# A perceiver layer in float32: maxima of single PSUM banks interleaved with half rounds of the projections

### Which function is being tuned?

```python
# x: (1, 128, 256); ctx: (1, 12544, 256); 16 heads of 16
def cross_attention(query_states, key_value_states, Wq, bq, Wk, bk, Wv, bv, Wo, bo):
    q = query_states @ Wq.T + bq
    k = key_value_states @ Wk.T + bk
    v = key_value_states @ Wv.T + bv
    # heads: (B, 16, S, 16); q is scaled by 0.25
    scores = einsum('bhqd,bhkd->bhqk', q, k)
    attn = softmax(scores, axis=-1)
    ctx = einsum('bhqk,bhkd->bqhd', attn, v).reshape(B, SQ, 256)
    return ctx @ Wo.T + bo

x = x + cross_attention(layernorm(x), ctx, ...)
x = x + linear_attention(layernorm(x), ...)                       # (128, 256), gated
x = x + causal_attention_and_mixture_of_experts(layernorm(x), ...)  # 8 experts, 2 taken, inner 512
```

### What does the change do?

- A unit of maxima was the same two products in both banks (four matmuls) and one reduction over 1024 columns; it is now two products in one bank and one reduction over 512 columns. A step has eight units in place of four, and each waits for the reading of the unit before the last (its own bank) in place of the last.
- In a step with a projection the products of units 4 to 7 alternate with products of the keys' or the values' projection on the other half of the contraction rows. Units 0 to 3 stay in pairs; units 2 and 3 come ahead of the first scores. The wait for the turned maxima's transfer moves from the second product of a step's first maxima to the middle of its second pair, and that for the context's low part from the second unit to the first pair.
- The steps before any scores (t < 5) have an order of their own, with single units between quarters of the projection.
- The last three steps of maxima, which have no projection, get `fill` matmuls, whose output is not used.
- The queue of transfers issues `max_rows` ahead of `keys_place` in a step that has both.
- ScalarE copies out the values up to step 5 (before: step 3); VectorE does the others as before.
- `block_max` writes its maxima straight to `bmax`, without the copy from `curmax`; the order of heads that the copy made is now made in the subtraction before the merge.
- In the steps after the last maxima, weighted values and turned parts are spread between the four groups of scores.

```diff
-UNITS = 4
+UNITS = 8
...
                 if CRING <= t + 6 < NS:
                     ctx_load(t + 6)
-                if t + 2 < NS:
-                    keys_place(t + 2)
                 for b in range(NB):
                     if t == last_step(b) + 1:
                         max_rows(b)
+                if t + 2 < NS:
+                    keys_place(t + 2)
                 if t == LAG:
                     sp.dma_start(biases[:, early:], dr["biases"][early:].partition_broadcast(P)).then_inc(S["ld_small"], 16)
...
                     keys_high(t + 2)
+                    if t + 2 <= EARLY + 2:
+                        values_out(t + 2)
                 if t + 4 < NS:
                     context_high(t + 4)
-                if t + 2 <= EARLY:
...
+            def keys_product(n, swapped, i):
+                t, (pw, pc, c) = i // 6, products[i % 6]
+                rows, cols = (top, low)[swapped], slice(t * SK, (t + 1) * SK)
+                if not swapped and i == 0:
+                    pe.wait_ge(S["kl_ready"], n)
+                if swapped and i == 0:
+                    pe.wait_ge(S["k_half"], n - EARLY + 1)
+                if swapped and i == 8:
+                    keys_placed(n - 2)
+                last = pe.matmul(k_bank[:, cols], wk[rows, pw, c, t * P:(t + 1) * P], cparts[n % 2][rows, pc, c, :],
+                                 start=not swapped and i == 0, stop=swapped and i % 6 == 5, skip_group_check=True)
+                if i == 11:
+                    last.then_inc(S["k_done" if swapped else "k_half"], 1)
+            def values_product(n, swapped, i):
+                j, (pw, pc, c) = i // 6, products[i % 6]
+                rows, cols = (low, top)[swapped], slice(j * D, (j + 1) * D)
+                if not swapped and i == 0:
+                    turned = [b for b in range(NB - 1) if last_step(b) == n - 4]
+                    if turned:
+                        pe.wait_ge(S["mt_read"], turned[0] + 1)
+                    else:
+                        pe.wait_ge(S["val_ready"], n)
+                if swapped and i == 0:
+                    pe.wait_ge(S["v_half"], n - EARLY + 1)
+                last = pe.matmul(v_bank[:, cols], cparts[n % 2][rows, pc, c, j * P:(j + 1) * P], wv[rows, pw, c, :],
+                                 start=not swapped and i == 0, stop=swapped and i % 6 == 5, skip_group_check=True)
+                if i == 11:
+                    last.then_inc(S["v_done" if swapped else "v_half"], 1)
             def project_both(n, swapped, first, end):
                 for i in range(first, end):
...
                     if swapped:
-                        if i == 0:
-                            pe.wait_ge(S["half_done"], n - EARLY + 1)
-                        if i == 8:
-                            keys_placed(n - 2)
-                        v_last, k_last = values_product(), keys_product()
+                        values_product(n, True, i)
+                        keys_product(n, True, i)
                     else:
-                        k_last, v_last = keys_product(), values_product()
-                        if i == 11:
-                            v_last.then_inc(S["half_done"], 1)
-                if swapped and end == 12:
-                    v_last.then_inc(S["v_done"], 1)
-                    k_last.then_inc(S["k_done"], 1)
-            def maxima(n, m):
+                        keys_product(n, False, i)
+                        values_product(n, False, i)
+            def max_product(n, u, i):
+                a, p, unit = u % 2, u // 2 * 2 + i, UNITS * n + u
+                if i == 0 and unit >= 2:
+                    pe.wait_ge(S["mx_read"], unit - 1)
+                rows = (top, low)[a]
+                last = pe.matmul(mx_bank[a][:, i * SK:(i + 1) * SK], qM[rows, p, :], kT[rows, n % RING, p, :],
+                                 start=True, stop=True)
+                if i == 1:
+                    last.then_inc(S["mx_done"], 1)
+            def maxima(n, u):
+                for i in range(2):
+                    max_product(n, u, i)
+            def maxima_both(n, m):
                 if m == 0 and (n == 0 or n + 2 >= NS):
                     keys_placed(n)
...
+                max_product(n, 2 * m, 0)
+                max_product(n, 2 * m + 1, 0)
+                if m == 0 and n + 3 < NS:
+                    pe.wait_ge(S["cl_ready"], n + 4)
+                for b in range(NB):
+                    if m == 1 and n == first_step(b) + LAG:
+                        pe.wait_ge(S["max_rows"], 32 * (b + 1))
+                max_product(n, 2 * m, 1)
+                max_product(n, 2 * m + 1, 1)
+            def fill(n):
+                for i in range(n):
+                    for rows, bank in ((top, k_bank), (low, v_bank)):
+                        pe.matmul(bank[:, 0:SK], ident_r[rows, :], qM[rows, 0:2, :], start=True, stop=True,
+                                  skip_group_check=True)
...
                 n = t - LAG
+                if t < LAG:
+                    maxima_both(t, 0)
+                    maxima(t, 2)
+                    maxima(t, 3)
+                    for b in range(NB - 1):
+                        if t == last_step(b) + 1:
+                            turn_max(b)
+                    project_both(t + 3, False, 0, 6)
+                    maxima(t, 4)
+                    project_both(t + 3, False, 6, 12)
+                    maxima(t, 5)
+                    project_both(t + 3, True, 0, 6)
+                    maxima(t, 6)
+                    project_both(t + 3, True, 6, 12)
+                    maxima(t, 7)
+                    continue
                 if t < NS:
-                    maxima(t, 0)
-                    if 0 <= n - 1:
+                    maxima_both(t, 0)
+                    if n >= 1:
                         weighted_values(n - 1, 0)
                         weighted_values(n - 1, 1)
                     for b in range(NB - 1):
                         if t == last_step(b) + 1:
                             turn_max(b)
-                    if 0 <= n:
-                        scores(n, 0)
-                    maxima(t, 1)
+                    maxima_both(t, 1)
+                    scores(n, 0)
                     if t + 3 < NS:
-                        project_both(t + 3, False, 0, 8)
-                    if 0 <= n:
+                        project_both(t + 3, False, 0, 4)
+                        for i in range(2):
+                            max_product(t, 4, i)
+                            values_product(t + 3, False, 4 + i)
                         scores(n, 1)
-                    maxima(t, 2)
-                    if t + 3 < NS:
-                        project_both(t + 3, False, 8, 12)
-                    if 0 <= n:
+                        for i in range(2):
+                            keys_product(t + 3, False, 4 + i)
+                            max_product(t, 5, i)
+                        project_both(t + 3, False, 6, 12)
                         scores(n, 2)
-                    if t + 3 < NS:
-                        project_both(t + 3, True, 0, 4)
-                    maxima(t, 3)
-                    if 0 <= n:
+                        for i in range(2):
+                            max_product(t, 6, i)
+                            keys_product(t + 3, True, i)
+                        for i in range(2):
+                            values_product(t + 3, True, i)
+                            max_product(t, 7, i)
+                        project_both(t + 3, True, 2, 6)
                         scores(n, 3)
-                    if t + 3 < NS:
-                        project_both(t + 3, True, 4, 12)
+                        project_both(t + 3, True, 6, 12)
+                    else:
+                        if t + 3 == NS:
+                            pe.wait_ge(S["kl_ready"], NS)
+                            pe.wait_ge(S["val_ready"], NS)
+                        fill(4)
+                        scores(n, 1)
+                        fill(2)
+                        maxima_both(t, 2)
+                        fill(2)
+                        scores(n, 2)
+                        fill(4)
+                        maxima_both(t, 3)
+                        scores(n, 3)
                     continue
...
                 if n < NS:
                     scores(n, 0)
                 if t > NS:
-                    weighted_values(n - 1, 0)
                     weighted_values(n - 1, 1)
-                for b in range(4 + 2 * (t - NS), 6 + 2 * (t - NS)):
-                    if b < NB - 1:
-                        turn_part(b)
                 if n < NS:
-                    for q in range(1, UNITS):
-                        scores(n, q)
+                    scores(n, 1)
+                    if 4 + 2 * (t - NS) < NB - 1:
+                        turn_part(4 + 2 * (t - NS))
+                    scores(n, 2)
+                    weighted_values(n, 0)
+                    scores(n, 3)
```

(74 more changed lines are left out.)

9 lines of the change are left out of this document (5 added, 4 removed).

### Where does the old version spend its time?

The page is one execution under the profiler, slowest core; times in us unless marked ns, Lnnn a source line. Parts: engine busy times, 40 slices in busy tenths (PEclk is TensorE's granted clock), DMA queues, the critical chain, the costliest instruction groups (busy, mean ns, idle before and its releaser), DMA issues.

```text
span 628.7 us, 19306 instructions
## 1 busy us (share of the span) xinstructions
PE 553.8 (88%) x8348; PEld 487.1 (77%) x8348; DVE 400.0 (64%) x591; ACT 327.9 (52%) x643; POOL 89.8 (14%) x75
## 2 busy tenths in 40 slices
PE   7777898999989899999989899998878788977797
PEld 7666797987889798888979888897756666846686
DVE  6476576776767677776757667676654202794674
ACT  3311365765666576666656756765554442024563
POOL 5631011011101111110111011010000000006000
PEclk9986699998999999999989989999887767987899
DMA  7985686885867778677758858774830004980000
GB/s 195 148 146 108 110 180 105 120 131 87 134 109 132 105 126 136 107 129 107 131 101 120 131 94 124 113 114 74 135 121 2 1 2 155 374 276 1 0 0 9
DMA packets 44628, 70.64 MB, mean 112 GB/s; under 512 B 6784, under 2 KB 15104, under 8 KB 44416
## 3 DMA queue, kind: packets, MB, share of 16 engines
q1 hardware_dynamic: 44304, 69.02, 58.8%
q10 hardware_dynamic: 240, 0.39, 0.5%
HBM read 30.53 MB, written 0.13 MB: 49 GB/s over the span
## 4 chain that ended last, share of the span: by engine, by line
PE 65%; DVE 15%; SPq 8%; DMA 7%; issue 3%; ACT 2%; POOL 0%; DVEq 0%
PE bank L686 14%; PE bank L669 12%; PE bank L608 12%; PE maxima L641 9%; DMA qmat<-maxT 7%; SPq L250 7%; DVE stepmax L1031 6%; PE bank L598 4%; PE bank L934 2%; DVE kst L1014 2%; PE maxima L918 2%; PE bank L918 1%; ACT probs L409 1%; PE bank L694 1%; SPq L263 1%
## 5 line engine op out<-in xcount | busy, mean ns | idle before, releaser
L1031 DVE TENSOR_REDUCE stepmax<-maxima 128x4 f32<-128x1024 f32 x196 | 239.8, 1224 | 143.8 <-PE maxima L641 140.3
L409 ACT ACTIVATE probs<-bank 128x512 f32<-128x512 f32 x392 | 212.8, 595 | 125.0 <-PE bank L669 125.0
L598 PE MATMUL bank<-cparts,wk 64*128 64x256 f32 x1104 | 175.5, 293 | 1.1 <-DVE kst L1014 1.1
L608 PE MATMUL bank<-wv,cparts 64*128 64x256 f32 x1104 | 174.7, 293 | 0.6 <-DVE val L1024 0.2
L598 PEld LDWEIGHTS bank<-cparts,wk 64*128 64x128 f32 x1104 | 150.8, 194 | 2.2 <-DVE kst L1014 2.2
L608 PEld LDWEIGHTS bank<-wv,cparts 64*128 64x128 f32 x1104 | 149.0, 194 | 3.7 <-PE bank L608 1.6
L669 PE MATMUL bank<-qmat,kT 64*128 64x128 f32 x1568 | 130.9, 284 | 10.8 <-ACT probs L409 10.8
L669 PEld LDWEIGHTS bank<-qmat,kT 64*128 64x128 f32 x1568 | 111.7, 196 | 25.5 <-ACT probs L409 13.5
L641 PE MATMUL maxima<-kT,qM 64*128 64x256 f32 x784 | 102.5, 331 | 27.1 <-DMA qmat<-maxT 14.6
L686 PE MATMUL bank<-probs,val 128*17 128x128 f32 x3136 | 112.8, 304 | 0.0
L323 POOL TENSOR_TENSOR cparts<-ctxT,cparts 128x512 fp32r<-128x512 f32 x49 | 62.6, 1278 | 346.9 <-ACT cparts L369 346.9
(11 more groups left out here) (205 smaller groups left out, 358.6 us busy)
## 6 DMA issues: line engine op xcount, KB each, us to landing
kT<-kst SPq DMA_DIRECT2D x291, 128.0 KB, 4.3
ctxT<-in_ctxT SPq DMA_DIRECT2D x49, 256.0 KB, 5.0
w<-in_w SPq DMA_DIRECT2D x24, 512.0 KB, 10.1
bias<-in_biases SPq DMA_DIRECT2D x1, 1024.0 KB, 6.6
kT<-kst ACTq DMA_DIRECT2D x3, 128.0 KB, 5.1
qmat<-maxT SPq DMA_DIRECT2D x24, 8.0 KB
w_xk<-in_w_xk SPq DMA_DIRECT2D x1, 256.0 KB, 2.9
w_xq<-in_w_xq SPq DMA_DIRECT2D x1, 256.0 KB, 3.5
```

The source lines that it names most:

```text
L409: act.activation(probs[k % PROBS][:, :, :], sc_bank[k % 3][:, :].rearrange("p (h q) -> p h q", q=P), ACT.Exp).then_inc(S["exp_ready"], 1)
L598: return pe.matmul(k_bank[:, cols], wk[k_rows, pw, c, t * P:(t + 1) * P], cparts[n % 2][k_rows, pc, c, :], start=begin, stop=finish, skip_ ...
L608: return pe.matmul(v_bank[:, cols], cparts[n % 2][v_rows, pc, c, t * P:(t + 1) * P], wv[v_rows, pw, c, :], start=begin, stop=finish, skip_ ...
L1031: dve.tensor_reduce(heads[:, :, 2 * m:2 * m + 2], mx[:, :].rearrange("p (a i k) -> p a i k", a=2, i=2), AX_X, ALU.max).then_inc(S["mx_read ...
```

### How fast was the old version?

| | |
|---|---|
| measured time, median of 3 | 630.51 us (624.34 to 633.16) |
| the profiled execution's own time | 630.48 us |
| its span | 628.7 us |
| mean granted TensorE clock | 0.921 |
| PE / PE weight load busy | 553.8 us (88%) / 487.1 us (77%) |
| VectorE busy | 400.0 us (64%) |
| ScalarE busy | 327.9 us (52%) |
| GpSimd busy | 89.8 us (14%) |

### Faster or slower?

Change in run time: -8.8%.

The kernel after takes 576.08 us (median; 568.49 to 576.33) against 631.84 us of the kernel before (624.34 to 635.33): a ratio of 0.9125, with a 95% interval of 0.9001 to 0.9248. The forecast was 614 us with a range of 598 to 631 us. The direction was right, and the gain was more than three times the forecast one.

What follows compares the result with a forecast made beforehand. TensorE was taken as the limit in the middle steps. From 630.5 us: 14 off (transfer wait), 4 (early steps), 4 (last steps), 6 added (VectorE), giving 614.5; predicted 614 us, range 598 to 631 us.

Steps and rivals of the forecast that it cites:

- The wait for the transfer of the turned maxima: Middle steps: TensorE's wait, once in each of 11 blocks, 14.6 us in all, would go; 14 us off.
- The last steps: Last steps, clock 0.68, ScalarE busy 11.8 of 30 us: weighted values between the scores feed ScalarE better; about 4 us off.
- The fill: Fill matmuls: they take time that is otherwise waited; no term of their own in the sum.
- VectorE's share: Later values' copy and unit 4's wait: 0.3 us in some 40 steps, 12 us lost; fewer pauses return about 6.
- The early steps: Early steps: TensorE waits up to 13.7 us for reductions; units of one bank overlap product and reduction; about 4 us off.

### Why was the prediction right in direction and wrong in size?

The main cause of the measured gain of 56 us is the one that the prediction put first, TensorE's wait for the turned maxima's transfer, but at well over its price of 14 us: with the transfers issued ahead of the keys' alone the kernel before went from 633.69 to 604.72 us, and the forty middle steps from 365.2 to 342.3 us. The second part, which the prediction priced at almost nothing, is the new order of the last steps, behind the last maxima, where TensorE's weighted values now stand in halves between the scores. That order alone, put into the kernel before, took their stretch from 53.3 to 34.3 us and the kernel from 631.13 to 615.23 us. Point by point:

**The wait for the transfer of the turned maxima, forecast at 14 us off: right mechanism, too small.** The prediction priced the wait at its own 14.6 us. It vanished, and with it went 22.9 us of the middle steps. The wait also costs what comes after it. In four of ten blocks the granted clock fell behind it: after a wait of 1.54 us it was 0.67 for 4 us, the 64 products of weighted values took 3.29 in place of 1.94 us, and the next interval took 9.85 in place of 8.25 us. The Trainium skill, "TensorE: Matmul & The Clock Gate", section "HAM oscillation — how this bites in real kernels", tells of a kernel whose transfer waits send TensorE back to the lower clock each time. This trace agrees in those four blocks, with 3.29 against 1.94 us, and not in the other six, where the clock stayed at 1.00. The prediction named two reasons why the wait would go, the transfers issued ahead of the keys' and the wait placed later. Either is enough: with the order of issue alone the kernel before took 604.72 us, with the later wait alone 606.51 us, and with the old order of issue put back the kernel after took 574.99 us, no more than it takes with the new one (576.08 us).

**The last steps, forecast at 4 us off: the step that failed most.** The prediction read there a clock of 0.68 and a ScalarE busy 11.8 of 30 us, said that weighted values between the scores would feed it better, and put 4 us on it without working through a step. The stretch lost 20.2 us. A step was almost a strict alternation. ScalarE stood still for 4.9 us while TensorE did 64 products in 3.6 us, at the lower clock, and then the turned parts; TensorE stood still 0.68 us ahead of three of the four groups of scores. In the new order a step takes 5.87 us, of which ScalarE works 4.3, and the clock is 1.00. With the old order put back the kernel after took 591.88 us, 15.8 us more. Order and clock both count: a step took 10.4 us in the old order at a clock of 0.67, 9.1 us in the old order at 0.81, 9.9 us in the new order at 0.50 (in one execution, with TensorE busy all the time) and 5.87 us in the new order at 1.00. No step of the old order ran wholly at the full clock; an estimate for it, from the step of 9.1 us with its 64 products at 1.94 in place of 3.11 us, is 8.0 us. The clock came up with the order: with the order alone it came back to 1.00 from 0.50, while with the fill matmuls alone it fell to 0.67 again about a step behind them.

**The fill, forecast at nothing ("time that is otherwise waited"): 4 to 5 us.** It held the clock at 1.00 through the last three steps of maxima; without it they took 29.2 in place of 24.0 us, at a clock of 0.67, and the kernel 579.44 in place of 576.08 us.

**VectorE's share, forecast at 12 us lost and 6 returned: the loss was somewhat too large, the return much too small.** The prediction had the products wait 0.1 us longer for the copy of the values and unit 4 wait 0.2 us for a reduction, in each step. The trace has 0.1 us for the first and, in the distances between products, 0.12 us for the second. Yet the middle steps gained 9.9 us beyond the transfer's wait (342.3 to 332.4 us), where the forecast had 6 us lost, so the gains were not 6 us but some 16 to 19 us, an estimate from these 9.9 us and a loss of 0.22 us in 30 to 40 steps. Taking the products of the last four units out of the projection's rounds, at the old distances, cost 6.9 us of that, and a plain step went from 8.05 to 8.19 us. In the kernel before a pair of units alone held TensorE 0.34 us (301.33 to 301.67 us) for two pairs of products, and two pairs of products inside a round of the projection take 0.23 us. That this pause at a change of group is what the pairing saves is argued from these times, not shown apart. Where the other 3 us come from stays open.

**The early steps, forecast at 4 us off: wrong.** The prediction took TensorE's 13.7 us of waits for the reductions as what limits them. Only 9.8 us of these lay in the first 80 us, and after the change 11.8 us do. With the old early order put back, the ninth keys came at 76.2 us, no later than in the kernel after (80.9 us). What held these steps was the clock of about 0.66. Twelve pairs of unused matmuls a step, which took it to 0.83 and 1.00, brought the ninth keys from 77.1 to 71.5 us and the kernel from 571.06 to 565.84 us. The prediction had the low clock before it and did not price it.

Measured by stretch, the sum is +1.0 - 32.8 - 4.1 - 20.2 + 2.0 = -54.1 us, against -14 - 4 - 4 + 6 = -16 us forecast.

### What carries over to other kernels?

A wait on TensorE is not worth only its own length: look at the granted clock and at the durations of the same instructions behind it, and price both. Where two engines take turns, write down one step of each with its idle times and halve the longer piece of work between the other's; an engine busy 40% of a stretch with a second one at a low clock is such a place. When a transfer is late by 1.5 us, moving the wait behind 1.9 us of work that does not need it does as much as moving the transfer ahead in its queue.

### What did the hardware show that was not expected?

The low clock went with short pauses. From 484 to 520 us in the kernel before TensorE waited ten times, 0.7 us at the longest, and was busy 29.2 of 36 us; the granted clock was 0.64 over the whole stretch. In the new order it was 1.00 with fewer waits of the same length (three from 441 to 468 us) and TensorE busy 24.4 of 27 us. But pauses are not the whole account. In the kernel after with the old order of issue the clock fell to 0.50 at 440.8 us, behind 16 us in which TensorE was busy 14.3 us, and stayed there for 17 us without a pause; what released it is open. And of the ten waits for the turned maxima in the middle steps, the four behind which the clock fell lasted 1.48 to 1.55 us, five of the others 1.21 to 1.36 us and one 1.49 us.

The unused matmuls, twelve pairs a step, cost nothing that shows in either place: the last steps of maxima in the kernel before went from 28.1 to 24.2 us, and with them in the first five steps the kernel took 565.84 in place of 571.06 us.

Two reductions of 512 columns took 1.29 us together (0.69 each) against 1.22 us for one of 1024 columns, so that halving a unit cost VectorE 0.07 us where two followed each other, not the 0.15 us that the single durations suggest.
